# Encoder jobs of a hybrid kernel: value products and second feed-forward layer at one place of TensorE's order

## The diff under test

TensorE: value products of quad 1 and up quarters 2 and 3 are interleaved after pass B of chunk 29, followed there by the whole of `ffn_down`; `max_transposes` goes from 34 to 31. ScalarE: `ffn_x` from 25 to 24. VectorE: `evac_max` from 34 to 31, `ffn_add` from 39 to 30. SyncE: `load_max` from 35 to 32. The rope jobs keep their places. The waits that went with `ffn_down` for the routing's reads move to `ot_transposes` (chunk 7 of the next job), `route_ranks` waits for `f_added`, and the first two key tiles of `pv` wait for three of the quad's four clears, the last two for the fourth.

```diff
@@ route_ranks
-                    i = ROUTE + S + 2
-                    if i <= ENC:
-                        pe.wait_ge(gelu_done, FT * i)
-                    else:
-                        pe.wait_ge(f_added, 2 * ENC - 1)
+                    pe.wait_ge(f_added, 2 * min(ROUTE + S + 2, ENC) - 1)
@@ pv
                         if b + j < CLEARED:
-                            pe.wait_ge(future_cleared, 4 * (QUADS * (b + j) + g + 1))
+                            pe.wait_ge(future_cleared, 4 * (QUADS * (b + j) + g) + 3)
...
+                    if tiles_of_keys[-1] == TT - 1 and b + j < CLEARED:
+                        pe.wait_ge(future_cleared, 4 * (QUADS * (b + j) + g + 1))
@@ ot_transposes
+                        if not rope_job and j >= ROUTE + 2:
+                            pe.wait_ge(slot_step, 3 * (j - ROUTE - 2) + 1)
+                            if last_of_group(j - ROUTE - 2):
+                                pe.wait_ge(table_step, 12 * group(j - ROUTE - 2) + 1)
@@ ffn_down
-                        if j > ROUTE:
-                            pe.wait_ge(slot_step, 3 * (j - ROUTE - 1) + 1)
-                            if last_of_group(j - ROUTE - 1):
-                                pe.wait_ge(table_step, 12 * group(j - ROUTE - 1) + 1)
@@ TensorE's extras
+                def up_at(ft, pos):
+                    return (lambda b, j: ffn_up(b, j, ft), -1, (pos, 1))
+                def quad_at(g, kts, pos):
+                    return (lambda b, j: pv(b, j, g, kts), 0, (pos, 1))
                 if not rope_job:
-                    extras += [(lambda b, j, ft=ft: ffn_up(b, j, ft), -1, ((26, 1), (27, 1), (30, 0), (30, 0))[ft])
-                               for ft in range(FT)]
-                second = ((22, 1), (23, 1), (25, 1)) if rope_job else ((30, 0),) * 3
+                    extras += [up_at(0, 26), up_at(1, 27), quad_at(1, (0,), 29), quad_at(1, (1,), 29),
+                               up_at(2, 29), up_at(3, 29), quad_at(1, (2, 3), 29)]
+                    extras += [(lambda b, j, t=t: ffn_down(b, j, t), -1, (29, 1)) for t in range(TT)]
...
-                extras += [(attn_transposes, -1, (15, 1)), (out_project, -1, (17, 1)), (max_transposes, 1, (31 if rope_job else 34, 1))]
+                extras += [(attn_transposes, -1, (15, 1)), (out_project, -1, (17, 1)), (max_transposes, 1, (31, 1))]
-                    extras += [(lambda b, j, t=t: ffn_down(b, j, t), -1, (35 + t, 1)) for t in range(TT)]
@@ ScalarE's extras
-                    extras += [(ffn_x, -1, (25, 1)), (ffn_gelu, -1, (27, 1))]
+                    extras += [(ffn_x, -1, (24, 1)), (ffn_gelu, -1, (27, 1))]
@@ VectorE's extras
-                extras += [(add_x, -1, (18, 1)), (negate_split, 1, (28, 1)), (evac_max, 1, (31 if rope_job else 34, 1)),
+                extras += [(add_x, -1, (18, 1)), (negate_split, 1, (28, 1)), (evac_max, 1, (31, 1)),
...
-                    extras += [(ffn_lns, -1, (19, 1)), (ffn_lna, -1, (21, 1)), (ffn_add, -1, (39, 1))]
+                    extras += [(ffn_lns, -1, (19, 1)), (ffn_lna, -1, (21, 1)), (ffn_add, -1, (30, 1))]
@@ SyncE's extras
-                          (lambda b, j: load(b, j, 1), 2, (20, 1)), (load_max, 1, (33 if rope_job else 35, 1)),
+                          (lambda b, j: load(b, j, 1), 2, (20, 1)), (load_max, 1, (33 if rope_job else 32, 1)),
```

More of the change, by code:

```diff
@@ L699, in attention @@
                     extras += [(project_v, 2, (10, 1))]
+                def up_at(ft, pos):
+                    return (lambda b, j: ffn_up(b, j, ft), -1, (pos, 1))
+                def quad_at(g, kts, pos):
+                    return (lambda b, j: pv(b, j, g, kts), 0, (pos, 1))
                 if not rope_job:
-                    extras += [(lambda b, j, ft=ft: ffn_up(b, j, ft), -1, ((26, 1), (27, 1), (30, 0), (30, 0))[ft])
-                               for ft in range(FT)]
-                second = ((22, 1), (23, 1), (25, 1)) if rope_job else ((30, 0),) * 3
+                    extras += [up_at(0, 26), up_at(1, 27), quad_at(1, (0,), 29), quad_at(1, (1,), 29),
+                               up_at(2, 29), up_at(3, 29), quad_at(1, (2, 3), 29)]
+                    extras += [(lambda b, j, t=t: ffn_down(b, j, t), -1, (29, 1)) for t in range(TT)]
+                second = ((22, 1), (23, 1), (25, 1))
                 third = ((32, 1), (33, 1), (34, 1)) if rope_job else ((33, 1), (34, 1), (35, 1))
-                for g, rel, at in ((0, 0, ((14, 1), (18, 1), (19, 1))), (1, 0, second), (2, 0, third)):
-                    for n, kts in enumerate(((0,), (1,), (2, 3))):
-                        extras += [(lambda b, j, g=g, kts=kts: pv(b, j, g, kts), rel, at[n])]
+                for g, rel, at in ((0, 0, ((14, 1), (18, 1), (19, 1))), (1, 0, second if rope_job else ()), (2, 0, third)):
+                    for kts, place in zip(((0,), (1,), (2, 3)), at):
+                        extras += [(lambda b, j, g=g, kts=kts: pv(b, j, g, kts), rel, place)]
                 for n, kts in enumerate(((0,), (1,), (2, 3))):
```

## The computation

```python
for i in range(4):
    xn = layer_norm(x, ln1_w[i], ln1_b[i])
    x = x + mha(xn, mask, in_proj_w[i], in_proj_b[i], out_proj_w[i], out_proj_b[i])
    xn = layer_norm(x, ln2_w[i], ln2_b[i])
    h = gelu(xn @ ffn1_w[i].T + ffn1_b[i], approximate=False)
    x = x + (h @ ffn2_w[i].T + ffn2_b[i])
```

## Baseline

| | |
|---|---|
| median of 3 runs | 2649.68 us (2644.77 to 2651.01) |
| profiled execution | 2642.89 us, span 2641.1 us |
| PE busy in the span | 86% |
| DVE busy | 67% |
| ACT busy | 56% |
| POOL busy | 35% |
| granted TensorE clock, mean | 0.951 |

### Its profile

How to read it: one execution, slowest core, us unless ns; L and a number is a source line. 1 busy time by engine, 2 the same in 40 slices (tenths; PEclk the granted TensorE clock), 3 DMA queues, 4 the chain that set the end, 5 groups by cost and what they waited for, 6 DMA issues and landing times.

```text
span 2641.1 us, 106828 instructions
## 1 busy us (share of the span) xinstructions
PE 2266.4 (86%) x46638; PEld 1420.7 (54%) x46638; DVE 1764.8 (67%) x5525; ACT 1467.4 (56%) x2646; POOL 911.7 (35%) x1037
## 2 busy tenths in 40 slices
PE   3689899899998998989989998896898877788993
PEld 1345555455554555555555555586664444445993
DVE  6877777777777777777778886432477777773312
ACT  0356666766667666666666565543334444455551
POOL 6333334333333343333333333322322343222226
PEclk9789999999999999999999999998999888988997
DMA  4253333333233333342322230356643222213784
GB/s 116 81 153 97 123 103 96 114 109 118 91 116 117 99 107 109 105 129 88 101 80 64 65 91 26 116 169 181 189 131 89 67 67 62 59 32 118 221 236 142
DMA packets 162546, 289.02 MB, mean 109 GB/s; under 512 B 28504, under 2 KB 116312, under 8 KB 160344
## 3 DMA queue, kind: packets, MB, share of 16 engines
q1 hardware_dynamic: 153696, 264.23, 32.9%
q0 software_dynamic: 8384, 17.97, 2.5%
HBM read 227.33 MB, written 95.96 MB: 122 GB/s over the span
## 4 chain that ended last, share of the span: by engine, by line
PE 55%; DVE 20%; ACT 11%; POOL 5%; issue 4%; DMA 3%; SPq 2%; POOLq 0%; ACTq 0%; DVEq 0%
PE bank L461 21%; PE bank L614 8%; PE bank L570 7%; DVE mx L1236 6%; PE bank L760 5%; PE bank L750 4%; ACT big L841 4%; PE bank L634 3%; ACT fhT L872 2%; POOL big L1534 1%; ACT L841 1%; ACT L872 1%; DVE stats L923 1%; PE bank L468 1%; DVE xn L936 1%
## 5 line engine op out<-in xcount | busy, mean ns | idle before, releaser
L841 ACT ACTIVATE big<-bank 128x512 f32<-128x512 f32 x1600 | 925.6, 599 | 744.4 <-PE bank L461 735.1
L1236 DVE TENSOR_REDUCE mx<-bank 128x16 f32<-128x512 f32 (+1 forms) x1440 | 902.9, 654 | 375.9 <-PE bank L578 373.5
L461 PE MATMUL bank<-QS,KS 99*32 99x512 bf16 (+3 forms) x10240 | 639.3, 308 | 41.0 <-ACT big L841 34.0
L570 PE MATMUL bank<-KS,QS 96*32 96x512 bf16 (+15 forms) x10240 | 574.2, 290 | 92.8 <-DVE mx L1236 57.9
L1534 POOL TENSOR_SCALAR_AFFINE_SELECT big<-big 128x768 f32<-128x768 f32 (+1 forms) x416 | 264.8, 661 | 696.1 <-ACT big L841 696.1
L614 PE MATMUL bank<-big,V 128*9 128x512 f32 (+3 forms) x5120 | 430.1, 443 | 8.9 <-POOL big L1534 6.8
L570 PEld LDWEIGHTS bank<-KS,QS 96*32 96x32 bf16 x10240 | 238.0, 98 | 364.6 <-DVE mx L1236 152.2
L461 PEld LDWEIGHTS bank<-QS,KS 99*32 99x32 bf16 x10240 | 216.6, 99 | 203.8 <-ACT big L841 95.7
L578 PE MATMUL bank<-mask_a,ident_b 128*32 128x64 bf16 (+1 forms) x5760 | 298.4, 195 | 0.0
L909 ACT ACTIVATE big<-bank,big 128x256 f32<-128x256 f32 x368 | 151.1, 471 | 219.4 <-PE bank L750 219.3
L614 PEld LDWEIGHTS bank<-big,V 128*9 128x9 f32 x5120 | 126.8, 92 | 145.1 <-issue 79.1
(11 more groups left out here) (216 smaller groups left out, 2902.4 us busy)
## 6 DMA issues: line engine op xcount, KB each, us to landing
big<-e_pack SPq DMA_DIRECT2D x92, 578.0 KB, 4.9
QS<-part_scr SPq DMA_DIRECT2D x480, 96.0 KB
KS<-part_scr SPq DMA_DIRECT2D x480, 96.0 KB
part_scr<-parts SPq DMA_DIRECT2D x80, 384.0 KB
x_rows<-in_alibi SPq DMA_DIRECT2D x47, 384.0 KB, 5.1
y_rows<-in_alibi SPq DMA_DIRECT2D x47, 384.0 KB, 5.8
big<-x_rows SPq DMA_DIRECT2D x92, 128.0 KB, 2.9
y_rows<-big SPq DMA_DIRECT2D x92, 128.0 KB
```

What stands on the lines that cost most here:

```text
L461: last = mm(out[c:c + 32], stationary[:, c:c + 32], moving, start=start, stop=stop)
L570: mm(bk[h * SUB:(h + 1) * SUB, col:col + w], Q[0:ROW_MAX, 4 * quad + h, i * SUB:(i + 1) * SUB], K[0:ROW_MAX, 4 * quad + h, 0:w], start=(co ...
L841: A(dst, src, ACT.Exp).then_inc(exp_done, 1)
L1236: v.tensor_reduce(mx[:, quad, k, 0:w], src, axis=AX.X, op=ALU.max).then_inc(a_used, 1)
```

## A guess before measuring

No engine is full (TensorE 86% busy); each job is a chain changing hands. -47.5 - 1.2 - 2.6 + 1.0 = -50.3 us from the profiled 2642.89 gives 2592.6; with the median 6.8 higher, 2600 us, range 2583 to 2638.

## Timing with the edit

Change in run time: -2.0%.

The changed kernel takes 2590.66 us (median of 8 runs, 2583.25 to 2597.15); the kernel before, in 8 runs beside them, 2644.73. The ratio is 0.9796, with a 95% interval from 0.9777 to 0.9816: 2.0% faster. 2600 was forecast, with a range from 2583 to 2638. The medians lie 54.1 us apart. The profiled execution of after took 2594.52 us, 48.4 less than that of before; the working forecast 50.3 less.

A forecast was written before the change was run, and what follows sets the result against it.

The forecast's parts named there:

- Column copy: ScalarE's copy at chunk 24: TensorE's 0.77 us wait goes, all up to the first Gelu comes 0.93 us earlier.
- The stretch: Chunk 29: no wait for the first Gelu, 0.33 us ahead of `ffn_down`, chunk 30's pass A 1.43 us later.
- Chunks 30 to 39: With `ffn_down` gone from there, quad 3's first value product comes 3.52 us sooner after chunk 30's pass A.
- The sum for a plain job: Per plain job -3.52 + 1.43 = -2.09 us, less 0.2 for four new handovers: 1.9 us gained, 47.5 over 25 jobs.
- Cost nothing: Waits moved to `ot_transposes` or relaxed cost nothing, since VectorE has 15 chunks for `places` before it.
- Fourth layer and ends: Six fourth-layer jobs gain 0.2 us each, 1.2 in all; first job -2.6 us; last job's uncovered Gelus +1.0 us.
- VectorE's bound: Rival, chance 0.22: VectorE's work after chunk 30's pass A sets the pace; 1.2 us a job gained, 2620 us.
- Given back: Rival, chance 0.07: the stretch's delay equals what chunks 30 to 39 gain; 2650 us, within 5.
- Late loads: Rival, chance 0.05: quad 2's stacked loads come late, TensorE waits 2.8 us a job; slower, 2672 us.
- Only the copy: Rival, chance 0.06: moved waits or relaxed clears bind, a job gains only the copy's 0.9 us; 2627 us.
- The signs named for being wrong: TensorE waiting 2 us or more a job for maxima, a pass A for a DMA, or chunk 0 over 0.5 us for maxima's rows.
- Table switch: ScalarE's Gelu table: skill page's 1.38 us drain, left out of the sum, would give some 3.3 us a job.

The follow-up runs named there:

- the first end experiment: The changed kernel with only the last encoder job's feed-forward back at its old places (quarters ahead of 30, second layer 35 to 38, addition 39): 2588.74 us.

## Afterwards

### Why the prediction was right, and where its sizes were off

**Column copy.** Forecast: wait gone, 0.93 us. Measured alone: 0.97. Held.

**The stretch.** Forecast from the transposes' start: first Gelu at +5.18, `ffn_down` at +8.69, T 1.43 later. Measured: +5.14, +8.65, and from transposes to T 12.17 us instead of 10.74, which is 1.43 later. The wait ahead of `ffn_down` stands as 0.16 us in the row and was forecast as 0.33, but this is one and the same gap: the row counts it from the end of the last matmul (730.12 + 0.83 = 730.95), the forecast from the distance of starts (730.12 + 0.65 = 730.77, which leaves 0.34).

**Chunks 30 to 39.** `evac_max` T + 3.0 and T + 3.00; normalisation's start T + 7.8 and T + 7.78; chunk 0 T + 8.3 and T + 8.30; first product of quad 3 T + 10.5 and T + 10.54. The costs in a stream from the earlier trace rows were the right ones, not those of an operation alone. The waits were at the places named, and the two larger ones smaller: 0.30, 0.37 and 0.22 us for 0.5, 0.5 and short ones.

**The sum for a plain job: the mis-sized term.** "I take 0.2 off for handovers": they cost nothing, and the job gained 2.07 us, not 1.9. The unreduced sum, -2.09, was the better number. Over 23 intervals that is 4 us more than forecast, of which this profile lost 1.9 again: 1.5 in the interval of 47.19 us, by the clock, and 0.4 in the one of 46.10, at full clock.

**"Cost nothing."** As costs, the relaxed waits and the moved maxima were counted at nothing. Measured alone they bring 0.36 and 0.22 us a job. The sum had them unseen in its -3.52 us, as the product's old wait of 0.30 and as positions from which the old gaps had vanished. The total was right, the account of whose it is was not: a reader would have put down 1.1 us to the stretch, and by the runs it is 0.52 (45.71 against the summed 46.23), if the three other gains add up.

**Fourth layer and ends.** First job: -2.6 us forecast, the wait of 2.61 is gone. The prediction overlooked the waits of the second and third job for the same DMAs, 1.12 and 0.73 us, gone as well. That the table's first row fits, -6.6 for -6.4, is luck in its parts: up to the first Gelu load after is 6.65 us ahead (172.24 for 178.89), and from there to the second it gains nothing (50.85 for 50.80) where a plain job gains 2.07. Fourth layer, first five: -1.0 forecast, +0.4 and -2.1 measured. The sixth interval: 5 us shorter, not forecast. After the last load: +1.0 forecast, +8.2 and +4.0 measured, and by the first end experiment not for the reason given. That these two misses cancel within 3 us (+3.2 in one pair, -2.3 in the other) was not foreseen, and the forecast owes it luck. The block of scatters makes VectorE wait more in after than in before (18.9 us for the root, in before 4.1 in the same gap); why it meets it there, no run here shows.

**The number.** 2600 was forecast and 2590.66 measured. 5.0 of the 9.3 us are the start: before's median was 2649.68 us in three runs and is 2644.73 in eight. The other 4.4 are the gain, 54.1 us between the medians for a forecast 49.7. The two profiled pairs show 48.4 and 47.3; the eight runs of after spread over 13.9 us.

**Rivals.** VectorE's bound (46.6 us a job) fell: 45.71, and taking 1.4 us off VectorE brings 0.05. Given back (47.8) fell. Late loads: no pass A waits for a DMA in after's list above. Only the copy: 0.97 of 2.07. The signs named for being wrong stayed away: TensorE's waits for maxima are 1.1 us a job (11.1 in ten), below the 2 named.

**Table switch.** The load takes 1.28 us and the first Gelu starts 1.30 after the load's start, twice a job, 2.07 us gained. The Trainium skill, "ScalarE: Activation LUTs", "What ACT_TABLE_LOAD costs", has 1.38 us of drain on top; by an estimate from that figure a job would have gained 3.3. The trace does not agree with it.

### What to carry to other kernels

To cover a table switch in an in-order list, look at both switches at once: work put under the first only moves the wait to the second (46.27 and 46.82 us against a summed 46.23 for neither, 45.71 for both). Take an operation's price from rows of a stream when it will stand in one, and add no allowance that no row shows. On an engine with a small operation that others wait for, a block of eight others ahead of it can hold them up for nearly its whole length (9.03 of 10 us here); spread them.

### What was not expected of the hardware

The clock drops within single jobs of identical code. Windows of after: us, busy time (and instructions) of PE, PEld, DVE, ACT and POOL, granted clock, DMA share, GB/s.

```profile
954.87:1002.06 47.19, 45.01 (x1072) 25.82 (x1068) 35.62 (x102) 33.02 (x55) 16.45 (x22) 0.96 0.37 118
1002.06:1047.78 45.72, 43.52 (x1072) 25.09 (x1068) 35.44 (x102) 32.84 (x55) 16.45 (x22) 1.00 0.30 93
...
997.00:998.00 1.00, 1.00 (x12) 0.67 (x14) 1.00 (x3) 0.15 (x1) 0.94 (x2) 0.50 0.46 143
998.00:999.00 1.00, 1.00 (x24) 0.53 (x18) 1.00 (x2) 0.73 (x2) 0.28 (x1) 0.50 0.46 143
999.00:1000.00 1.00, 1.00 (x20) 0.50 (x16) 0.78 (x2) 0.69 (x2) 0.00 (x0) 0.50 1.36 397
```

One job is 1.47 us longer than its neighbour: three microseconds, from 997 to 1000 us, at 0.50, the lower of TensorE's two levels (1.2 of 2.4 GHz). TensorE stood still for 0.68 us (995.09) and 0.40 us (996.74) just before, but it does so in every job. The second execution of after has no such job in its 23, the one with the scatters of one sequence spread has five of 1.5 us. (The interval of 46.10 us is another matter: its clock is 1.00 throughout, TensorE is busy in it for 43.92 us instead of 43.52, and why is open.) In the kernel with the second layer late, 17 of 23 jobs have it, at one of two places; here right behind its own wait for exponential 28, in a stretch in which TensorE was busy for 1.29 of 2 us:

```profile
607.35:609.35 2.00, 1.29 (x56) 0.91 (x60) 0.57 (x1) 1.91 (x5) 0.78 (x1) 1.00 0.17 74
609.35:611.35 2.00, 1.77 (x36) 0.56 (x28) 2.00 (x7) 1.77 (x4) 0.44 (x2) 0.58 0.04 10
```

So a pause may cost a second time, some 1.5 us, where the clock falls behind it. That fewer pauses make fewer such jobs is not shown: both profiles of before, with waits of 1.25 us in each job, have none in 46, the two of after one in 46. The Trainium skill, "TensorE: Matmul & The Clock Gate", section "A second HAM failure mode: psum-queue depth-cycling", describes a clock that goes to and fro from short idle times between groups of matmuls; these rows agree with it in so far as the clock falls behind short pauses, but in most kernels here it does so in few jobs or none. What picks the job in which it falls, no run here shows.
